# First retention stage: scores of two sequences in four banks, masks of 1024 columns, values for head pairs, wrong halves dropped by matmuls

**Profile.** One profiled execution on the slowest core, in us unless ns is written; L12 is line 12 of the kernel. 1 busy time (PEld: TensorE's weight loads), 2 busy tenths in 40 slices (PEclk: granted clock), 3 DMA queues, 4 the chain that ended last, 5 costly groups with the idle time before them and its releaser, 6 DMA issues. The chain is left out here.

```text
span 2738.7 us, 53414 instructions
## 1 busy us (share of the span) xinstructions
PE 2452.8 (90%) x17636; PEld 1702.4 (62%) x17636; DVE 1662.5 (61%) x5023; ACT 1153.0 (42%) x2375; POOL 1017.1 (37%) x1096
## 2 busy tenths in 40 slices
PE   5999999999999189999999488888888799999998
PEld 2666666666666145544455266666666688888887
DVE  3777777777776323333333276666665577776776
ACT  2343434444343122222222166666664455454553
POOL 3265555555554420000000466665660022222223
PEclk7999999999999589999999699999999899999999
DMA  2111111111110144444444131111110000000000
GB/s 65 33 49 48 48 49 54 44 55 45 51 46 24 56 145 138 137 136 134 134 135 138 55 107 32 32 31 31 31 32 2 4 16 17 17 16 13 17 17 20
DMA packets 74060, 154.09 MB, mean 56 GB/s; under 512 B 16408, under 2 KB 34465, under 8 KB 73834
## 3 DMA queue, kind: packets, MB, share of 16 engines
q0 software_dynamic: 30256, 77.38, 9.0%
q1 hardware_dynamic: 43128, 74.36, 8.9%
q10 hardware_dynamic: 576, 1.05, 0.1%
HBM read 105.02 MB, written 47.71 MB: 56 GB/s over the span
## 5 line engine op out<-in xcount | busy, mean ns | idle before, releaser
L1228 DVE TENSOR_SCALAR b_hT<-b_hbank,b_w 128x512 f32<-128x512 f32 x142 | 106.6, 751 | 358.6 <-PE b_hbank L1118 358.6
L283 POOL DMA_INDIRECT sent<-a_xn_mid,a_pos_cur x256 | 257.0, 1004 | 84.4 <-issue 84.4
L1380 POOL DMA_INDIRECT c_rows<-done,c_cur_pos x256 | 245.4, 959 | 75.7 <-issue 71.4
L402 PE MATMUL a_bank<-a_masked,a_vpad 128*32 128x128 f32 x2048 | 272.1, 277 | 1.2 <-DVE a_masked L660 1.1
L1118 PE MATMUL b_hbank<-b_xT,b_w 128*128 128x512 f32 x568 | 257.1, 595 | 1.4 <-DMA b_w<-pack_dram 1.4
L388 PE MATMUL a_bank<-a_qeo,a_kT 32*128 32x256 f32 x1024 | 255.7, 406 | 0.0
L1126 PE MATMUL b_bank<-b_hT,b_w 128*128 128x512 f32 x568 | 255.5, 592 | 0.0
L402 PEld LDWEIGHTS a_bank<-a_masked,a_vpad 128*32 128x32 f32 x2048 | 203.1, 110 | 67.6 <-issue 59.7
L660 DVE TENSOR_TENSOR a_masked<-a_bank,a_tabs 128x512 f32<-128x512 f32 x256 | 174.5, 683 | 96.1 <-PE a_bank L388 89.9
L2125 PE MATMUL d_bank<-d_g_diag,tv 126*128 126x224 f32 (+1 forms) x1184 | 228.0, 356 | 3.5 <-issue 3.5
L1095 POOL DMA_DIRECT2D done<-b_y x71 | 38.4, 541 | 513.8 <-DVE b_y L1235 513.8
(11 more groups left out here) (233 smaller groups left out, 4815.7 us busy)
## 6 DMA issues: line engine op xcount, KB each, us to landing
b_w<-pack_dram SPq DMA_DIRECT2D x71, 514.5 KB, 3.5
b_x<-sent SPq DMA_DIRECT2D x71, 256.0 KB, 3.2
done<-b_y POOLq DMA_DIRECT2D x71, 256.0 KB, 2.3
out_dram<-h_all SPq DMA_DIRECT2D x32, 256.0 KB, 2.3
tv<-tv_dram SPq DMA_DIRECT2D x1, 4662.0 KB
sent<-a_xn_mid,a_pos_cur POOLq DMA_INDIRECT x256, 2.3
c_rows<-done,c_cur_pos POOLq DMA_INDIRECT x256
sent<-b_zeros SPq DMA_DIRECT2D x11, 256.0 KB, 3.0
```

The costliest lines, as they stand in the source:

```text
L283: pool.indirect_dma_start(out=sent_d, out_offset=bass.IndirectOffsetOnAxis(ap=pos_cur[:, g.par, b, k:k + 1], axis=0), in_=xn_mid[:, g.par, ...
L402: m = nc.tensor.matmul(out_bank[32 * r:32 * r + 32, b * T:(b + 1) * T], vpad[:, g.par, b, r, 2 * a:2 * a + 2, :], masked[:, u % 4, i, a, : ...
L1380: pool.indirect_dma_start(out=rows[:, g.par, b, k, :], out_offset=None, in_=done_d, in_offset=bass.IndirectOffsetOnAxis(ap=cur_pos[:, g.pa ...
```

**Old kernel.**

| | before |
|---|---|
| kernel time, median of 3 (range) | 2764.05 us (2756.85 to 2766.5) |
| the profiled execution's own time | 2740.51 us |
| its span | 2738.7 us |
| busy over the span: TensorE, VectorE, ScalarE, GpSimd | 2452.8, 1662.5, 1153.0, 1017.1 us |
| stage window 100 to 820 us: groups in it | 27 (each operation made once a group appears 27 times) |
| the turn of k (4 transposes, L375) | 0.65 us |
| k copy after it (ScalarE, L581) | 0.78 us |
| turn of out (4 transposes, L432), out plus x (VectorE, L736) | 0.60 us, 0.69 us |
| GpSimd: sum of q or k (L298, L292); one gather or scatter, start to start | 1.26 to 1.27 us; about 1.27 us |

**Computes.**

```python
q = xpos(X @ Wq)
k = group_norm(xpos(X @ Wk))
v = X @ Wv
q = q * sigmoid(q)                                   # then split into 8 heads of 16 channels
scores = einsum('bhsd,bhtd->bhst', q, k)
out = einsum('bhst,bhtd->bhsd', scores * decay, v)   # decay is lower triangular, 0.9 ** (n - m)
out = relu(out + X)
```

**Modification.**

- Scores: all four pairs of heads of two sequences are made in a row (8 matmuls, partition blocks in turn) into four banks; two such halves p = 0, 1 make a group.
- Masks: VectorE multiplies two banks, 1024 columns, at once; four masks for a group.
- Values: unpadded values (`values_in`), 32 channels of a pair against both heads' scores (256 columns), four column blocks in turn into `z_bank`. The result holds each head's channels once with the right scores and once with the wrong ones.
- ScalarE copies z_bank to SBUF. Eight matmuls against `only[0]` and `only[1]` (diagonals that keep even or odd heads) turn it and drop the wrong halves; they add onto x, which four matmuls against the identity put in `route_bank` first. These take the place of the add of x on VectorE and of the four transposes of `out`.
- The two products of q with its sigmoid and the head masks leave VectorE: ScalarE makes two Silu activations with the head mask as scale.
- With four banks for scores and one each for z and routing, two (`work`) are left for all else, where three were; the waits and the order of calls follow.

The diff leaves out the small hunks, and most of the lines taken away, which stand in the functions above; the orders of calls on each engine are given as they now are.

```diff
+        score_banks = [ctx.enter_context(nc.psum_tensor(f"a_scores{i}", [P, 2, 512], F32)) for i in range(2)]
+        z_bank, route_bank, *work = (ctx.enter_context(nc.psum_tensor(f"a_bank{i}", [P, 512], F32)) for i in range(4))
...
+        values_in = sb("values", [P, 2, GB, D])
+        masked = sb("masked", [P, 2, 4, 2, 2, T])
+        z = sb("z", [P, GB, 2, T])
...
             def tok(g):
                 pe.wait_ge(gathered[g.par], g.turn * (16 * GB) + 16 * GB)
+                if g.is_past(2):
+                    pe.wait_ge(kT_ready, g.n - 1)
+                elif g.is_past(1):
+                    pe.wait_ge(kT_ready, 1)
+                nc.tensor.matmul(work[1][:], shift_dn, rows[:, g.par, :, 0:D], start=True, stop=False)
+                nc.tensor.matmul(work[1][:], shift_up, rows[:, g.par, :, 2 * D:3 * D],
                                  start=False, stop=True).then_inc(tok_made, 1)
+            def turn_x(g, routed=None):
                 pe.wait_ge(xn_ready, g.n + 1)
+                if routed:
+                    pe.wait_ge(mid_xT, routed.n + 1)
+                elif g.is_past(1):
+                    pe.wait_ge(v_ready, g.n * GB - 1)
+                for b in range(GB):
+                    m = nc.tensor.transpose(work[0][:, b * T:(b + 1) * T], xn[:, b, :], ident)
                 m.then_inc(x_turned, 1)
+            def q_proj(g, i, ahead):
                 if i == 0:
                     pe.wait_ge(xT_ready, g.n + 1)
+                elif ahead:
+                    pe.wait_ge(h_ready, ahead.n + 1)
+                else:
+                    pe.wait_ge(kT_ready, g.n)
+                nc.tensor.matmul(work[i][:], (wq, wqs)[i][:], xT[:, g.par, :], start=True,
                                  stop=True).then_inc(q_full, 1)
...
+            def scores(g, p):
+
+                if p == 0:
                     pe.wait_ge(q_ready, g.n + 1)
                     pe.wait_ge(kT_ready, g.n + 1)
+                if p or g.is_past(1):
+                    pe.wait_ge(mask_done, g.n * 4 + 2 * p)
                 for i in range(2):
+                    b = 2 * p + i
+                    for r in range(4):
+                        rr = slice(32 * r, 32 * r + 32)
+                        m = nc.tensor.matmul(score_banks[r // 2][:, r % 2, i * 256:(i + 1) * 256],
+                                             kT[rr, g.par, b, :], qeo[rr, g.par, b, :, :], start=True, stop=True)
+                        if i == 1:
+                            m.then_inc(scored, 1)
+
+            def values(g, p):
+
+                pe.wait_ge(mask_done, g.n * 4 + 2 * p + 2)
+                if p == 0:
                     pe.wait_ge(v_ready, g.n * GB + GB)
+                if p or g.is_past(1):
+                    pe.wait_ge(z_copied, g.n * 2 + p)
                 for i in range(2):
+                    b = 2 * p + i
+                    for r in range(4):
+                        rr = slice(32 * r, 32 * r + 32)
+                        m = nc.tensor.matmul(z_bank[rr, i * 256:(i + 1) * 256], values_in[:, g.par, b, rr],
+                                             masked[:, p, r, i, :, :], start=True, stop=True)
+                m.then_inc(pv_done, 1)
+
+            def keep_x(g, routed, prev):
+
+                if routed:
+                    pe.wait_ge(lg_ready, routed.n + 1)
+                elif prev:
+                    pe.wait_ge(fin_done, prev.n + 1)
+                for b in range(GB):
+                    m = nc.tensor.matmul(route_bank[:, b * D:(b + 1) * D], xT[:, g.par, b * T:(b + 1) * T], ident,
+                                         start=(b == 0), stop=False)
+                m.then_inc(out_kept, 1)
+
+            def add_heads(g):
+
+                pe.wait_ge(z_copied, g.n * 2 + 2)
+                for b in range(GB):
                     for a in range(2):
+                        m = nc.tensor.matmul(route_bank[:, b * D:(b + 1) * D], z[:, b, a, :], only[a],
+                                             start=False, stop=(a == 1 and b == GB - 1))
+                m.then_inc(out_full, 1)
+
+            def turn_mid(g, nxt):
                 pe.wait_ge(mid_xn, g.n + 1)
+                if nxt:
+                    pe.wait_ge(v_ready, nxt.n * GB + 3)
                 else:
+                    pe.wait_ge(xT_ready, NG)
+                    pe.wait_ge(mid_xT, g.n)
+                for b in range(GB):
+                    m = nc.tensor.transpose(work[0][:, b * T:(b + 1) * T], xn_mid[:, g.par, b, :], ident)
                 m.then_inc(mid_turned, 1)
+            def gate(g, chosen, prev):
                 pe.wait_ge(mid_xT, g.n + 1)
+                if chosen:
+                    pe.wait_ge(placed, chosen.n + 1)
+                else:
+                    pe.wait_ge(fin_done, prev.n + 1)
                 for b in range(GB):
                     m = nc.tensor.matmul(route_bank[:, b * E:(b + 1) * E], xT_mid[:, b * T:(b + 1) * T],
                                          gate_w[:], start=True, stop=True)
                 m.then_inc(gated, 1)
...
                 scores(g, 0)
+                if ahead:
+                    tok(ahead)
+                if prev:
+                    values(prev, 1)
+                if nxt:
+                    q_proj(nxt, 0, ahead)
+                if prev:
+                    add_heads(prev)
+                if nxt:
+                    q_proj(nxt, 1, ahead)
                     kkv(nxt, 0)
                     kkv(nxt, 1)
+                if chosen:
+                    rank_tokens(chosen, prev)
                 if nxt:
                     kkv(nxt, 2)
                     kkv(nxt, 3)
                 if routed:
+                    turn_mid(routed, nxt)
+                scores(g, 1)
+                values(g, 0)
                 if routed:
+                    gate(routed, chosen, prev)
+                if ahead:
+                    turn_x(ahead, routed)
                 if nxt:
                     turn_k(nxt)
+                keep_x(g, routed, prev)
...
+                    act.wait_ge(out_kept, g.n - 1)
+                nc.scalar.activation(xT[:, g.par, :], work[0][:], ACT.Copy).then_inc(xT_ready, 1)
             def v_copy(g, b):
                 act.wait_ge(krot_ready, g.n * GB + (b + 1))
+                if b == 0 and g.is_past(2):
+                    act.wait_ge(pv_done, g.n * 2 - 2)
+                nc.scalar.activation(values_in[:, g.par, b, :], work[b % 2][:, 2 * D:3 * D],
+                                     ACT.Copy).then_inc(v_ready, 1)
+
+            def z_copy(g, p):
+                act.wait_ge(pv_done, g.n * 2 + p + 1)
+                if p == 0 and g.is_past(1):
+                    act.wait_ge(out_full, g.n)
+                nc.scalar.activation(z[:, 2 * p:2 * p + 2, :, :].rearrange("p b a t -> p (b a t)"), z_bank[:],
+                                     ACT.Copy).then_inc(z_copied, 1)
...
+            def q_silu(g):
+
                 act.wait_ge(qx_ready, g.n + 1)
+                for a in range(2):
+                    m = nc.scalar.activation(qeo[:, g.par, :, a, :], qx[:].rearrange("p (b t) -> p b t", b=GB), ACT.Silu,
+                                             scale=of_head[a])
+                m.then_inc(q_ready, 1)
...
                     x_copy(nxt)
+                if prev:
+                    z_copy(prev, 1)
                 if g.is_past(3):
                     gate_keep(g.before().before().before())
                 if nxt:
+                    v_copy(nxt, 0)
+                    v_copy(nxt, 1)
                 if routed:
                     mid_normalise(routed)
                 if nxt:
+                    v_copy(nxt, 2)
+                    v_copy(nxt, 3)
+                    q_silu(nxt)
+                if ahead:
+                    ln_std(ahead)
                 if routed:
                     mid_copy(routed)
+                z_copy(g, 0)
                 if ahead:
                     normalise(ahead)
+                if nxt:
+                    k_square(nxt)
                 if prev:
                     mid_ln_std(prev)
                 if nxt:
+                    k_std(nxt)
...
+            def mask(g, p, i):
+
+                dve.wait_ge(scored, g.n * 8 + 4 * p + 2 * i + 2)
+                if i == 0 and g.is_past(1):
+                    dve.wait_ge(pv_done, g.n * 2 + p - 1)
                 v.tensor_tensor(
+                    masked[:, p, 2 * i:2 * i + 2, :, :, :].rearrange("p r b a t -> p (r b a) t"),
+                    score_banks[i][:].rearrange("p r (x t) -> p (r x) t", t=T),
+                    over(decay.unsqueeze(1), [P, 8, T]), ALU.mult).then_inc(mask_done, 1)
...
+                for i in range(2):
+                    mask(g, 0, i)
+                if ahead:
+                    h_sum(ahead)
                 if chosen:
                     dve.wait_ge(lg_ready, chosen.n + 1)
+                if nxt:
+                    q_rotate(nxt, 0)
                 if chosen:
                     find_top(chosen)
```

(131 more changed lines are left out.)

110 lines of the change are left out of this document (6 added, 104 removed).

**Outcome.** The edit cost 4.6% of the run time.

| | before | after |
|---|---|---|
| kernel time, median | 2756.74 us (10 runs, 2749.74 to 2766.5) | 2886.69 us (9 runs, 2877.27 to 2891.54) |
| ratio, 95% interval | | 1.0461 [1.0441, 1.0481] |
| span of the profiled execution | 2738.7 us | 2884.3 us |
| first load of the experts' big matmuls (the stage before is over) | 969.7 us | 1107.1 us |

The changed kernel is 4.6% slower, about 130 us. In the two profiled executions, whose spans are 145.6 us apart, the experts' first big matmul starts 137 us later, so nearly all of the loss is in the first retention. (The 860 us given for this stage above are where TensorE's full load ends in the kernel before; the last groups are still routed behind it.)

The account below looks back on a forecast made before the run. TensorE bounded the first retention; afterwards a loop through VectorE would: 17.0 us of its work, 3.0 of other engines, 2.3 of waits, 22.3 us a group. Saving 4.4 us x 32 = 140 us gave 2628 us, between 2570 and 2695.

Parts of the forecast that it names:

- Score and value matmuls over four blocks: First retention on TensorE: scores and values over four blocks cost 4.5 us a group in place of 16.5.
- The added matmuls: First retention on TensorE: 12 added matmuls of 128 columns at 0.265 us each cost 3.2 us a group.
- TensorE would stop being the bound: First retention: TensorE, busy 700.0 of 720 us before, falls to about 17 us a group.
- a loop through VectorE: First retention: scores, masks, VectorE's program to the scaled k, its turn, copy and next scores set a 22.3 us period.
- About 17 us of VectorE's work in the loop: First retention: VectorE's work falls from 20.2 to 17.5 us a group, about 17.0 us of it in the loop.
- 3.0 us of other engines: First retention's loop: work of engines other than VectorE, with the handovers, some 3.0 us a group.
- 2.3 us of waits inside: First retention's loop: waits estimated at 2.3 us a group, as two banks serve projections, embedding and turns.
- The sum: First retention's period: 17.0 us of VectorE's work, 3.0 of other engines with handovers, 2.3 of waits, making 22.3 us.
- The closing part: End of the first retention's loop: turn of k 0.65 us, its copy 0.78, next scores about 1.1.
- The way to end slower: First retention: VectorE keeps 6.4 us idle, loop 26.9 us or more; with lower clock about 2785 us; chance of slower 0.03.
- that rival: First retention: VectorE keeps its idle time and TensorE's clock falls, about 2785 us; chance of ending slower 0.03.
- TensorE's forecast load of 17 us: First retention: TensorE's work a group after the change, with cheaper scores and values, added matmuls and no transposes of out.

**Why the prediction was wrong.**

The time was forecast at 2628 us (2570 to 2695) and came at 2886.69 us against 2756.74 us before: 4.6% slower, not 5% faster.

The main cause: the change took TensorE's work off the critical path, and a loop between VectorE and TensorE took its place (scores, masks, the rest of VectorE's program up to the scaled k, the turn of k, the next scores), with waits in it made by TensorE's order of work. VectorE idled 12.5 us a group where it had idled 6.4, the period went from 26.7 to 31.7 us, and the kernel lost 130 us. Moving two calls on TensorE, with the same work, took 124 of the 130 us back (2762.31 us). Part of the loop's length was TensorE's clock, which fell to 1.2 GHz behind its own waits: filling these waits with useless matmuls, without moving anything, took back about 64 us (2822.45 us). The two figures overlap. The moved calls also shorten a wait of TensorE and so bring the clock back for the projections behind it (their mean record fell from 690 to 510 ns); with the calls moved, the useless matmuls brought nothing (2763.27 us). How much of the 130 us is order and how much is clock stays open. And neither run reaches the forecast: with the calls moved a group takes 27.3 us, where 22.3 were forecast, and VectorE still idles 9.2 us of it.

Point by point:

- *Score and value matmuls over four blocks would run side by side, 4.5 us a group in place of 16.5.* Right: 5.4 us measured, and nearly all of the excess is the clock. At full clock the eight score matmuls of a half took 1.15 us and the eight of the values 1.07, 4.4 us a group; the first half's scores ran at half clock and took 2.09 us. The Trainium skill, "TensorE: Matmul & The Clock Gate", section "Part 3: Packing small matmuls — row/col tiling", tells to run several matmuls concurrently in one array when they need few rows or columns; the trace agrees.
- *The added matmuls would cost 3.2 us.* 3.8 us measured, near enough.
- *TensorE would stop being the bound, and a loop through VectorE would set the period.* Right in kind. TensorE was busy for 22.2 us a group, part of it at half clock, where about 17 were forecast; yet it idled 9.5 us. The loop was named; its length of 22.3 us was 9.4 us short.
- *About 17 us of VectorE's work in the loop (17.5 in all).* 19.2 us a group measured, 1.7 us more. Over 1 us of that is instructions that ran beside GpSimd's sum of q; the cast of the indices took 0.73 us on average where it had taken 0.16.
- *3.0 us of other engines and 2.3 us of waits inside.* **This is the step that failed.** The sum left VectorE 22.3 - 17.5 = 4.8 us of idle time in a group, and 12.5 us were measured: 7.7 of the 9.4 us by which the period was missed. The 12.5 us are 5.9 for scores of both halves, 2.6 for projections of k and v, 1.7 and 0.9 for those of q, and 1.4 of smaller ones. The closing part (turn of k, its copy, scores) was forecast at 3.0 us with the handovers; in the group read it left VectorE idle for 4.96 us, at half clock, and for 2.50 us in a group read with useless matmuls in the waits, at full clock. So that term holds at full clock; the 2.3 us estimated for all other waits is what failed, as they took some 8 us. The inner waits were not priced call by call, though the order of calls was in the diff: the second projection of q stood behind eight matmuls that drop the wrong halves (1.95 us), the second half's scores behind the last projections and a turn, and these behind ScalarE's copies.
- *The way to end slower: VectorE keeps all its idle time, 6.4 us a group, and the clock falls: about 2785 us.* The nearest to what came, but ending slower was given a chance of 3% only. It took VectorE's old idle time for the most there could be, and the new order made twice as much.
- *The clock was named in that rival and stood in no term of the sum.* TensorE's forecast load of 17 us in 22 already meant some 5 us of waits a group. The trace of before had a warning that was read and not used: in 820 to 920 us, where TensorE was busy for 76 of 100 us, the granted clock was 0.84, against 0.99 in the full window ahead of it.

**What to carry to other kernels.**

When a change relieves the engine that was the bound, write the new period as a walk through the other engines' programs in their order, and price each wait by what stands ahead in the releasing engine's queue; the sum of busy times said little here, where no engine was saturated. A call that another engine waits for goes ahead of one that nobody waits for: moving two calls was worth 124 us here. And a TensorE that is made faster but then has to wait may run the rest at half clock. Useless matmuls in such a wait help only where they reach up to the work behind it: they brought 64 us in one order of calls and nothing in another.

**What the runs showed of the hardware.**

The clock. In the changed kernel TensorE was all but idle for 5.3 us and then worked 7.3 us at a granted clock of 0.50, which is 1.2 GHz; before, with idle times of at most 0.8 us at its one listed wait, it was at 0.99. In the kernel with the two calls moved and useless matmuls in the waits it also fell to 0.55 behind an idle time of 2.3 us and a stretch of 2.8 us with 1.9 us of work. The Trainium skill, "TensorE: Matmul & The Clock Gate", section "HAM oscillation — how this bites in real kernels", warns of half rate for matmuls that wait on something in between; here the trace agrees, and the wait is for VectorE rather than for DMA. Adding 7 useless matmuls to each group of the changed kernel made it about 64 us faster.

VectorE beside GpSimd. The timeline of the changed kernel shows a cast of 128x8 elements that lasts until GpSimd's sum has ended:

```profile
416.77 1.68 DVE L797 CAST a_index_f<-a_index 128x8 f32<-128x8 uint32 x1
417.14 1.27 POOL L293 TENSOR_TENSOR a_qx<-a_qa,a_qb 128x512 f32<-128x512 f32 x1
418.48 0.29 DVE L800 TENSOR_TENSOR a_one_hot<-a_gate_c,a_index_f 128x32 f32<-128x32 f32 x2
```

The sum ends at 418.41 and the cast at 418.45; before, such a cast took 0.16 us. The additions to the counts show the same within one kernel. This is their row in the changed kernel, with the shortest, the median and the longest in ns:

```profile
L812 DVE TENSOR_TENSOR a_taken<-a_taken,a_both x88: 166/167/1941, 135.8 to 802.0; 128x8 f32<-128x8 f32 x88
```

The seven of these 88 that ran beside the sum of q took 1.87 us on average, and each ended 0.03 to 0.04 us after the sum; the other 81 took 167 ns. Not every instruction is held: the means and variances of the embedding (BATCH_NORM_AGGREGATE, L703) took 155 ns beside GpSimd's sum of k as they did before the change. The Trainium skill, "SBUF — State Buffer", section "Who interferes with whom", says that casts can contend with GpSimd for a pair of ports that VectorE shares with it, the later one being blocked for the whole of the other's instruction, and that an instruction of VectorE with two inputs in SBUF contends with one of GpSimd that reads SBUF. That both kinds stretch up to the end of the sum agrees. By their recorded starts the stretched instructions came first (this cast 0.37 us ahead of the sum), so that the later one is the one blocked is not what these rows show. No run here took the sum of q away from GpSimd, so that this costs over 1 us a group in the changed kernel rests on the durations alone.
